# Laying out the block maxima once per partition in DRAM instead of broadcasting two rows, in an NF4 feed-forward kernel

### What does this kernel compute?

```python
B, C, L, M, BLOCK = 4, 512, 1024, 3584, 64      # x is (4, 512, 1024) float32

x = x + attn(layernorm(x))                      # attention over the batch dim of 4, per position l
x = x + ffn(layernorm(x))

def dequant_nf4(q, absmax, shape):              # 16 code values, one scale per 64 weights
    w = NF4_CODE[q.reshape(-1)]
    w = w.reshape(-1, BLOCK) * absmax[:, None]
    return w.reshape(shape)

def ffn(x, ...):
    Wg = dequant_nf4(gate_q, gate_absmax, (M, HD))
    Wu = dequant_nf4(up_q, up_absmax, (M, HD))
    Wd = dequant_nf4(down_q, down_absmax, (HD, M))
    h = silu(x @ Wg.T) * (x @ Wu.T)
    return h @ Wd.T
```

### What does the change do?

In DRAM a job's maxima are two rows of 1024 values: partitions 0 to 63 need the first, 64 to 127 the second. Before, the load read them through an access pattern of 2 x 64 x 1024 in which the middle dimension has stride 0. After, the host repeats each row 64 times, so `a_dram` holds 84 x 128 x 1024 values, and the load is a plain 128 x 1024 transfer, as that of the codes is. The bytes that arrive in SBUF, the destinations, the semaphores and the order of the issues stay as they are.

```diff
             def load_absm(k):
                 mem, t, _ = absm_at(k)
-                sp.dma_start(mem, a_stream[k, :, :].rearrange("(o t) n -> o t n", o=2)
-                             .broadcast_to([2, BLOCK, 1024])).then_inc(absm_in[t], 16)
+                sp.dma_start(mem, a_stream[k, :, :]).then_inc(absm_in[t], 16)
...
     order = list(stream_order())
     q_stream = np.stack([q_half[mat][i, half] for mat, i, half in order])
-    a_stream = np.stack([a_half[mat][i, half] for mat, i, half in order])
+
+    a_stream = np.stack([np.repeat(a_half[mat][i, half], BLOCK, axis=0) for mat, i, half in order])
```

### What did one profiled run look like?

The page is one execution under the profiler, slowest core; times in us unless marked ns, Lnnn a source line. Parts: engine busy times, 40 slices in busy tenths (PEclk is TensorE's granted clock), DMA queues, the critical chain, the costliest instruction groups (busy, mean ns, idle before and its releaser), DMA issues.

```text
span 1844.8 us, 20240 instructions
## 1 busy us (share of the span) xinstructions
PE 1662.7 (90%) x7840; PEld 791.1 (43%) x7840; DVE 1261.2 (68%) x1620; ACT 1033.3 (56%) x1116; POOL 68.8 (4%) x98
## 2 busy tenths in 40 slices
PE   6865669999999999999999999956888899999987
PEld 6753224444444444444444444422333344444433
DVE  7887546767667668567676676645577685766687
ACT  5735457677677667676776766635695553430000
POOL 3162000000000000000000000000000000000000
PEclk9997889999999999999999999978999999999998
DMA  6221023233223233142232232334444454543375
GB/s 243 102 121 40 1 83 109 89 107 140 91 105 131 82 117 127 68 146 89 106 140 91 104 131 80 121 109 172 150 137 138 152 168 140 167 125 128 104 254 201
DMA packets 75672, 226.39 MB, mean 123 GB/s; under 512 B 4024, under 2 KB 18744, under 8 KB 75064
## 3 DMA queue, kind: packets, MB, share of 16 engines
q1 hardware_dynamic: 75576, 225.10, 34.8%
HBM read 156.93 MB, written 68.16 MB: 122 GB/s over the span
## 4 chain that ended last, share of the span: by engine, by line
PE 71%; DVE 11%; DMA 10%; issue 4%; ACT 3%; SPq 0%; POOL 0%; DVEq 0%; ACTq 0%; POOLq 0%
PE ps L1380 18%; PE ps L1382 18%; PE ps L1381 18%; PE ps L1495 6%; PE ps L1497 6%; PE ps L1496 6%; DMA gs<-h_dram 4%; DMA out_dram<-xb 1%; DVE xa L1232 1%; DMA xa<-h_dram 1%; DVE stats L846 1%; DMA codes<-q_dram 1%; ACT codes L600 1%; DVE tmp L918 1%; PE ps L1349 1%
## 5 line engine op out<-in xcount | busy, mean ns | idle before, releaser
L600 ACT ACTIVATE codes<-codes 128x1024 f32<-128x1024 f32 (+1 forms) x576 | 606.6, 1054 | 97.8 <-DMA codes<-q_dram 86.1
L1232 DVE SCALAR_TENSOR_TENSOR xb<-ps,y_back,xb 128x512 f32<-128x512 f32 x175 | 129.8, 749 | 96.9 <-PE ps L1497 92.7
L1380 PE MATMUL ps<-xb,rw 128*128 128x512 f16 x392 | 151.2, 386 | 32.1 <-DVE rw L1077 13.9
L1380 PE MATMUL ps<-xa,wg 128*128 128x512 f16 x392 | 150.3, 383 | 22.4 <-DVE xa L1040 19.9
L1380 PE MATMUL ps<-xb,wg 128*128 128x512 f16 x392 | 149.6, 382 | 9.8 <-DVE rw L1056 9.8
L1382 PE MATMUL ps<-xb,rw 128*128 128x512 f16 x392 | 151.4, 386 | 0.0
L1381 PE MATMUL ps<-xb,rw 128*128 128x512 f16 x392 | 151.3, 386 | 0.0
L1382 PE MATMUL ps<-xa,wg 128*128 128x512 f16 x392 | 150.1, 383 | 0.0
L1381 PE MATMUL ps<-xa,wg 128*128 128x512 f16 x392 | 150.0, 383 | 0.0
L1381 PE MATMUL ps<-xa,rw 128*128 128x512 f16 x392 | 149.8, 382 | 0.0
L1380 PE MATMUL ps<-xa,rw 128*128 128x512 f16 x392 | 149.7, 382 | 0.0
(11 more groups left out here) (230 smaller groups left out, 2866.1 us busy)
## 6 DMA issues: line engine op xcount, KB each, us to landing
codes<-q_dram SPq DMA_DIRECT2D x72, 512.0 KB, 13.6
absm<-a_dram SPq DMA_DIRECT2D x69, 512.0 KB
h_dram<-rw SPq DMA_DIRECT2D x28, 1024.0 KB, 12.9
h_dram<-rw SPq DMA_DIRECT2D x28, 768.0 KB, 13.2
gs<-h_dram SPq DMA_DIRECT2D x24, 896.0 KB, 4.9
gs<-h_dram SPq DMA_DIRECT2D x16, 1344.0 KB, 10.7
xa<-h_dram SPq DMA_DIRECT2D x8, 896.0 KB, 6.4
xa<-a_dram SPq DMA_DIRECT2D x13, 512.0 KB
```

Of the source, the lines that this page charges most:

```text
L600: fn(real, real if step else whole, ACT.Prelu, bias=at0, scale=slope, alpha=left).then_inc(bends_done, 1)
L1232: return v.scalar_tensor_tensor(out=dst, in0=ps[:, bank, :], scalar=y_back[:, 0:1], in1=dst, op0=ALU.mult, op1=ALU.add)
L1380: mm(dst, w_hi, x_hi, start=(start and kt == 0), stop=False, skip_group_check=True)
```

### How long did it take before?

| | before |
|---|---|
| time, median of 3 runs | 1843.11 us (1840.61 to 1845.25) |
| the profiled execution: its time, its span | 1846.52 us, 1844.8 us |
| TensorE (PE) busy | 1662.7 us, 90% |
| VectorE (DVE) busy | 1261.2 us, 68% |
| ScalarE (ACT) busy | 1033.3 us, 56% |
| main DMA queue, share of 16 engines' span | 34.8% |
| DMA in the chain that ended last | 10% |
| mean granted TensorE clock | 0.961 |

### Did it help?

Change in run time: -2.9%.

The kernel after takes 1791.22 us (median of 4 runs, 1786.59 to 1792.07) where the kernel before took 1842.28 us in the same comparison. The ratio is 0.9712, with a 95% interval of 0.9698 to 0.9727, so some 51 us, or 2.9%, are gone. The profiled execution has a span of 1790.3 us, and its mean granted TensorE clock is 0.971. The execution of the kernel before that was profiled took 1846.52 us, 4 us above its median, so differences between the two profiles add up to 54.5 us and not to 51.

What follows compares the result with a forecast made beforehand. TensorE, busy for 90% of the span, was taken to stand still where loads landed late. Gains of 8 + 10 + 28 + 4 = 50 us, less about 4 us, gave 1797 us, range 1772 to 1824 us.

Steps and rivals of the forecast that it cites:

- The mechanism: Tail at share 0.13 is the maxima's broadcast on 2 of 16 engines, estimated 12 us; as 128 rows about 1.4 us.
- Codes at 242 us: Codes loaded at 242 us, landing after 13.76 us, should land in some 5 to 6 us, giving back 8 us.
- Maxima at the start of the down part: Maxima loaded at 1211 us, landing after 15.74 us, should land in some 5 to 6 us, giving back 10 us.
- TensorE's waits for h: In the down part, loads of h should land before the previous unit ends, so waits of 28 us go.
- Clock: After each gap TensorE runs a while at a lower clock; 4 us were taken as gained for that.
- I took 4 us off: About 4 us subtracted from the summed gain, as VectorE or ScalarE will end some of TensorE's waits soon after.
- The rival: Tail isn't the maxima's; plain load no faster, disturbs stores of h: about 1850 us; chances: within 0.3% 0.04, slower 0.03.

### Why was the prediction right, and where its terms missed?

**The mechanism held.** The prediction read a tail at a DMA share of 0.13 as the load of the maxima, held on 2 of 16 engines by its outer dimension of 2, and said that a layout of 128 rows would spread it. The main cause of the 51 us is this: the load of the maxima, with an outer dimension of 2, ran on 2 of the 16 DMA engines, and the loads behind it landed late. It was shown by itself. With 128 distinct rows in DRAM but the outer dimension of 2 kept, the kernel took 1843.44 us against 1840.21 us of the kernel before (ratio 1.0011, interval 0.9999 to 1.0022). With the old two rows in DRAM, each read 64 times, but loads whose outer dimension is 64, it took 1791.79 us, as the kernel after does (1791.22). The layout in DRAM brings the gain only by what it does to the shape of the load. With an outer dimension of 4, the tail had a share of 0.23 and 88 GB/s in place of 0.13 and 43 GB/s, and the kernel took 1800.74 us.

The Trainium skill, DMA: Bandwidth & Descriptors, section "Why a DMA increments its semaphore by 16 and not by 1", states that a load is split over the largest number of engines up to 16 that divides the slowest dimension of both its patterns. The traces agree for each outer dimension tried: a tail at a share of 0.12 to 0.13 for 2, of 0.23 for 4, and no such tail for 64 or 128. The Trainium skill, same page, section "Rules for kernel authors", warns of a leading dimension below 16, as 2 and 4 are here. It also says there that splitting a transfer into two halves of the partitions brings nothing. Against the plain load that agrees (1791.79 and 1791.22 us); against the load with an outer dimension of 2, the split was worth 48 us here, since it changed that dimension.

**What matters is less the maxima than what stands behind them.** VectorE waited for maxima in one notable place (22.2 us, and 13.7 us since). Codes and hidden activations issued after the maxima landed late. The reading that fits is that they need the same two engines too, so that they land only once these have caught up: in the down part, codes issued ahead of the maxima instead landed after 7.1 us in place of 16.5 us. In the gate and up part the codes landed after 13.6 us in the median before, and after 4.6 us since, and yet TensorE had no gap to lose there after 300 us: it was busy throughout in both profiles up to the down part. In the down part the load of h for the coming unit has to land while TensorE works on the unit between, and with up to 19.5 us to landing it often did not. The experiments place the gain. With the plain load for the 58 early jobs alone the kernel took 1834.54 us (0.3% less than before), with it for the 26 late jobs alone 1798.28 us (2.25% less).

In the two profiles, from 241 us on, TensorE's idle time fell from 105.8 to 62.8 us, and its busy time, for the same matmuls, by 11.0 us. Of the 43.0 us of idle time, 8.3 went ahead of the down part, 12.4 in the change to it and its first units, and 22.1 in its other units.

**The total was near, its terms less so.** The prediction was 1797 us, in a range of 1772 to 1824, and 1791.22 us came. That it came so near is in part luck, as one term gave too little, and the clock and a wait that was not counted gave more. By terms:

- Codes at 242 us: 8 us forecast; they landed 9.2 us earlier (13.76 to 4.61 us), and the stretch from there to the down part got 9.2 us shorter. Sized well.
- Maxima at the start of the down part: 10 us forecast. The load landed 8.5 us earlier (15.74 to 7.26 us), and the stretch from the first load of h to the first following store of h went from 45.6 to 36.1 us, 9.5 us. Sized well.
- TensorE's waits for h: 28 us forecast to go; 28.0 - 10.1 = 17.9 us went. This term failed in one place. The wait that stayed, 11.3 us before and 10.1 us after, doesn't come from a load that stands behind maxima, but from one that is issued late: SyncE's fixed order puts it behind the last stores of h, which wait for VectorE. It took as long to landing before (7.56 us) as after (7.62 us). The chain of the kernel after shows that (start us, us, what):

```profile
1249.63 1.68 DVE rw L1123
...
1251.33 0.36 SPq L393
...
1252.94 1.16 SPq L364
...
1254.37 7.62 DMA xa<-h_dram
...
1262.03 0.61 PE ps L1494
```

- What the prediction didn't count made up for it. The waits list of the kernel before has 11.6 us of TensorE's idle time as "issue", in two pieces of the down part. One began at 1441.9 us. Of the two loads of h in the third row here, the first was issued at 1432.31 us, behind a load of maxima and one of codes:

```profile
1425.82 0.53 SPq L368 DMA_DIRECT2D absm<-a_dram  x1
1426.39 2.18 SPq L364 DMA_DIRECT2D codes<-q_dram  x1
1432.31 10.02 SPq L438 DMA_DIRECT2D gs<-h_dram  x2
```

```profile
1448.68 0.58 PE L1495 MATMUL ps<-rw,gs 128*128 128x512 f16 x1 [6.74 <-issue]
```

  The last line names no releaser, but this load took 16.3 us to landing, so it landed at 1448.6 us, just before TensorE went on at 1448.68 us. The other piece, of 4.9 us, ended at 1351.50 us in the same way: of two loads of h issued at 1333.58 and 1334.10 us, the first took 17.8 us to landing (so until 1351.4 us) and the second 19.5 us. These pieces stay at 11.4 us with broadcasts in the down part alone, shrink to 2.9 us with an outer dimension of 4, and are gone in the kernel after. So they were waits for late loads of h too: with them, such waits came to 39.6 us before and 10.1 us after.
- Clock: 4 us forecast. The matmuls after 241 us took 11.0 us less for the same count (1497.9 to 1486.9 us busy over the same stretches). This term was too small by 7 us. A matmul after the gap above took 0.58 to 0.63 us, at a granted clock of 0.50 (1.2 GHz), and 0.38 us before it, at 1.00 (2.4 GHz). The granted clock of the longest stretch of the down part (427.1 us before, 397.7 us after) rose from 0.98 to 1.00.
- I took 4 us off because VectorE or ScalarE might end the waits next. That was near: in that stretch TensorE's waits for VectorE at the first matmul of a product (line 1495 before, 1494 after) grew from 4.5 + 3.6 = 8.1 us to 5.4 + 5.5 = 10.9 us, in pieces of at most 2.2 us. That gave back 2.8 us.

**The rival did not come.** The way to a loss was that the plain load moves no faster and disturbs the stores of h. But the stores of h land after 4.2 and 4.7 us in the median, and 12.9 and 13.2 us before.

**What stays open.** With the broadcast kept and the codes issued ahead of the maxima in the down part, codes landed after 7.1 us in place of 16.5 us, and the kernel took 1851.89 us, 11 us more than before. Codes that merely land early are thus not what brings the gain in the down part. But ScalarE's waits for them stayed (121.2 us against 123.8 us), so what weights that are ready early would bring isn't shown. Of the 11 us, the profile, itself 7.8 us longer than that of the kernel before, has 2.7 us in TensorE's waits for loads of h and 4.8 us in matmuls at the lower clock. Why the loads of h landed later in this order stays open. That transfers behind the maxima wait on the same two engines is read from when they land; no profile here shows single engines.

### What carries over to other kernels?

Look at the DMA share in short windows, not its mean: here a tail at 2/16 or 4/16 with nothing else moving gave away a transfer with an outer dimension of 2 or 4, though the page's mean share was a third. In this kernel the cost was mostly paid by other transfers of the queue, and only where one of them had little slack, so look for the waits there. Reshape such a load (repeat rows in DRAM, or one load per half of the partitions) so that its outer dimension is large: 64 and 128 both brought the full gain. Repeated reading of the same DRAM row needed no cure here.

### What did the runs show of the hardware that was not expected?

- The shape of a load sets the time of its issue as well: 533 ns in the median with an outer dimension of 2, 559 ns with 4, 328 ns with the plain 128 x 1024, 592 ns for each of two loads of 64 rows by broadcast. Two rows, of before and of after:

```profile
L368 SPq DMA_DIRECT2D absm<-a_dram x69: 506/533/3352, 14.5 to 1632.9; - x69
```

```profile
L368 SPq DMA_DIRECT2D absm<-a_dram x69: 327/328/3321, 14.3 to 1584.3; - x69
```

- The page lists no landing time for loads on 2 or 4 engines, and gives one as soon as they run on all (3.7 us after). Before the change the slow transfer itself was thus the one without a number, and it showed in the landing of its neighbours.
- Going from 2 engines to 4 brought 39.5 of the some 49 us that all 16 bring. By an estimate from 43, 88 and 387 GB/s, the 512 KB take 12, 6 and 1.4 us, so that 4 engines save little over half of the transfer's time but four fifths of the loss. The loss is thus not in proportion to the duration of the transfer. That it starts where it exceeds the slack of the loads behind it is my reading.
